# Two key-value heads on the 128 contraction rows, in the first attention of a two-layer transformer

**Profile.** How to read it: one execution, slowest core, us unless ns; L and a number is a source line. 1 busy time by engine, 2 the same in 40 slices (tenths; PEclk the granted TensorE clock), 3 DMA queues, 4 the chain that set the end, 5 groups by cost and what they waited for, 6 DMA issues and landing times.

```text
span 204.2 us, 4486 instructions; the slowest of 8 cores (202.6 to 204.2 us)
## 1 busy us (share of the span) xinstructions
PE 175.7 (86%) x1672; PEld 104.4 (51%) x1672; DVE 173.4 (85%) x351; ACT 102.3 (50%) x236; POOL 110.8 (54%) x107
## 2 busy tenths in 40 slices
PE   7568788999999297999999698779799988999794
PEld 2145652444554152444655355356455666888571
DVE  5486979978799988699787999999999999895675
ACT  2106699779888256357774731432422251525541
POOL 5465720089999999442443617940648665533110
PEclk9958999999999969999999999999999999999999
DMA  5999999970000000000000000121000120000001
GB/s 162 247 325 307 265 322 300 330 151 2 3 0 3 2 0 0 3 0 0 3 3 0 2 3 0 27 54 27 16 0 0 29 53 16 0 0 3 0 0 51
DMA packets 13684, 13.83 MB, mean 68 GB/s; under 512 B 5632, under 2 KB 12000, under 8 KB 13408
## 3 DMA queue, kind: packets, MB, share of 16 engines
q1 hardware_dynamic: 12960, 13.03, 22.1%
q10 hardware_dynamic: 704, 0.52, 1.0%
HBM read 12.24 MB, written 0.26 MB: 61 GB/s over the span
## 4 chain that ended last, share of the span: by engine, by line
DVE 40%; PE 28%; issue 8%; ACT 4%; POOL 4%; ACTq 0%; DVEq 0%; POOLq 0%
PE psum L721 5%; PE psum L708 5%; PE psum L668 5%; DVE mneg L1483 5%; DVE xn L360 3%; PE psum L902 3%; DVE area L1539 3%; DVE area L1561 2%; DVE mneg L1413 2%; PE psum L753 2%; DVE area L1559 2%; ACT area L1210 2%; DVE less L1598 2%; DVE area L1534 2%; DVE area L472 2%
## 5 line engine op out<-in xcount | busy, mean ns | idle before, releaser
L1210 ACT ACTIVATE area<-psum 128x320 f32<-128x320 f32 (+1 forms) x96 | 42.5, 496 | 19.2 <-PE psum L708 17.5
L1483 DVE TENSOR_REDUCE mneg<-psum 128x1 f16<-128x1024 f32 x31 | 36.8, 1218 | 7.4 <-PE psum L668 7.3
L708 PE MATMUL psum<-area 128*128 128x320 f16 (+1 forms) x96 | 28.5, 337 | 1.1 <-ACT area L1210 0.7
L721 PE MATMUL psum<-area 128*32 128x160 f32 (+1 forms) x512 | 22.7, 295 | 0.3 <-DVE thr L1425 0.3
L668 PE MATMUL psum<-area 128*128 128x512 f16 x62 | 19.0, 389 | 4.5 <-DVE mneg L1483 3.7
L1822 POOL TENSOR_TENSOR area<-area 128x512 f32<-128x512 f32 (+1 forms) x11 | 14.3, 1303 | 10.0 <-DVE area L1539 10.0
L721 PEld LDWEIGHTS psum<-area 128*32 128x32 f32 x512 | 12.9, 110 | 9.7 <-issue 6.3
L349 POOL TENSOR_SCALAR rstd<-mv 128x1 f32<-128x1 f32 (+2 forms) x12 | 2.8, 234 | 27.4 <-DVE mv L342 27.3
L708 PEld LDWEIGHTS psum<-area 128*128 128x128 f16 x96 | 9.1, 98 | 16.6 <-ACT area L1210 8.9
L1805 POOL TENSOR_SCALAR t<-area,thr 128x1408 f16<-128x1408 f32 (+2 forms) x4 | 12.1, 3032 | 9.6 <-DVE thr L1425 9.5
L902 PE MATMUL psum<-wo_s,area 128*128 128x256 f32 x64 | 15.1, 381 | 0.2 <-ACT area L1255 0.2
(11 more groups left out here) (143 smaller groups left out, 426.3 us busy)
## 6 DMA issues: line engine op xcount, KB each, us to landing
area<-f1w SPq DMA_DIRECT2D x2, 1024.0 KB, 16.1
wq_s<-wq SPq DMA_DIRECT2D x1, 2048.0 KB, 12.4
wo_s<-wo SPq DMA_DIRECT2D x1, 2048.0 KB, 18.1
area<-w SPq DMA_DIRECT2D x2, 704.0 KB, 10.5
area<-x_in SPq DMA_DIRECT2D x4, 256.0 KB, 7.2
area<-vals SPq DMA_DIRECT2D x32, 32.0 KB, 1.9
area<-w SPq DMA_DIRECT2D x1, 640.0 KB, 12.0
wk_s<-wk SPq DMA_DIRECT2D x1, 512.0 KB, 6.7
```

Of the source, the lines that this page charges most:

```text
L708: MM(bank(score_bank(step, part))[:, 0:heads * group_size(step)], KT[:, j, kt * P:(kt + 1) * P], q, start=True, stop=True).then_inc(st_rea ...
L721: last = MM(psum[QD * h:QD * h + QD, 7, 0:n], V0[:, kt, GJ[r][1], :], prob0[:, step % PR, h * n:(h + 1) * n], start=(kt == 0), stop=(kt == ...
L1210: act.activation(prob0[:, step % PR, part * n:(part + 1) * n], bank(score_bank(step, part))[:, 0:n], ACT.Exp, scale=float(D0) ** -0.5).the ...
L1483: dve.tensor_reduce(mneg[:, which:which + 1], psum[:, b:b + 2, :], AX.XY, ALU.max, negate=True).then_inc(max_done, 1)
```

**Timings so far.**

| | us |
|---|---|
| median of 3 runs | 207.28 (206.43 to 207.31) |
| the profiled execution's own time | 205.99 |
| its span, slowest core | 204.2 |
| TensorE busy | 175.7 (86%) |
| VectorE busy | 173.4 (85%) |
| ScalarE busy | 102.3 (50%) |
| GpSimd busy | 110.8 (54%) |

**Task.**

```python
x = x + _L0_attn_ref(_layernorm(x), Wq, Wk, Wv, Wo)      # x: (2, 1024, 256)
x = x + _L0_ffn_ref(_layernorm(x), w1, w2, w3)           # ternary weights: mean |w| first
x = x + _L1_attn_ref(_layernorm(x), wq, wk, wv, wo)
x = x + _L1_ffn_ref(_layernorm(x), w1, b1, w2, b2)       # ternary weights

def _L0_attn_ref(hidden_states, Wq, Wk, Wv, Wo):
    q, k, v = ...                      # 16, 4, 4 heads of 16
    q, k = _apply_rope(q), _apply_rope(k)
    scores = einsum('bshd,bthd->bhst', q, k) * 16 ** -0.5
    attn = softmax(scores, axis=-1)    # no mask
    return einsum('bhst,bthd->bshd', attn, v).reshape(b, s, 256) @ Wo
```

**Modification.** A head still has 64 rows, but the segments now are q as high, high, pad, low against k as high, low, pad, high; the product of the two low halves is no longer formed. The row of the negated maximum lies in the pad (row 32 of the 64). Two key-value heads lie one above the other: heads 0 and 1 in rows 0 to 63, heads 2 and 3 in rows 64 to 127, and every product for scores or maxima reads 64 rows, at row 0 or 64. The heads are taken in the order 0, 2, 1, 3, so that the maxima of the next head use the other half than the scores of this one, and the first maxima product is issued between the two score products of a step. Two heads are turned by one transpose, 10 where there were 20, and a copy out of PSUM reads 128 partitions and half the columns. The fills of rows 64 to 127 are gone. The loads of the six raw feed-forward weight pieces are issued only when x and the four small tables have landed. On VectorE, the first two pieces of the second layer's ternary weights come after the last maxima of the first group, not among them; the zeroing of wo0_s goes from GpSimd to VectorE; and the reciprocal is written to PSUM in place.

```diff
+KV_ORDER = (0, 2, 1, 3)
+PAIRS = H0 // 2
-MT = [(g, j, i) for g in range(NG) for j in range(KV0) for i in range(GQC[g] // P)]
+MT = [(g, j, i) for g in range(NG) for j in KV_ORDER for i in range(GQC[g] // P)]
+TMAX = 2 * D0
-        KT = cut(KV0 * S, F16).rearrange("p (h s) -> p h s", h=KV0)
+        KT = cut(KV0 // 2 * S, F16).rearrange("p (i s) -> p i s", i=KV0 // 2)
+        def paired(area, u, h0, h1):
+            return area[:, u % QR, h0:h1, :].rearrange("p (i e) (r d) -> p e i r d", e=2, r=4)
+        def by_half(area, u, h0, h1):
+            return area[:, u % QR, h0:h1, :].rearrange("p (e i) d -> p e i d", e=2)
+        def half_rows(j):
+            return slice(TW * (j // 2), TW * (j // 2) + TW)
+        def max_row(j):
+            return slice(TW * (j // 2) + TMAX, TW * (j // 2) + TMAX + 1)
...
+            for i in range(4):
+                e.wait_ge(xk_loaded[i], 16)
+            e.wait_ge(loaded, 16 * 3)
             loads(rawt_loaded,
...
-                    for h in range(h0, h1):
-                        last = pe.transpose(bank16(o)[0:TW, (h - h0) * P:(h - h0) * P + rows],
-                                            T16[0:rows, u % QR, h, :], id16[0:rows, 0:rows])
+                    for i in range(i0, i1):
+                        last = pe.transpose(bank16(o)[:, (i - i0) * P:(i - i0) * P + rows],
+                                            T16[0:rows, u % QR, 2 * i:2 * i + 2, :].rearrange("p e c -> p (e c)"), id16[0:rows, 0:rows])
...
+            def key_maxima(n, part):
+                kind, which, b = slots[n]
+                j = MT[which][1]
+                return MM(bank(b + part), queries(which), keys(j, part * BANK, BANK), start=True, stop=True, tile_position=(TW * (j // 2), 0))
...
-                MM(bank(score_bank(step, part))[:, 0:heads * group_size(step)], KT[:, j, kt * P:(kt + 1) * P], q,
-                   start=True, stop=True).then_inc(st_ready, 1)
+                MM(bank(score_bank(step, part))[:, 0:heads * group_size(step)], keys(j, kt * P, P), q,
+                   start=True, stop=True, tile_position=(TW * (j // 2), 0)).then_inc(st_ready, 1)
...
                 else:
                     if step + 1 < NST:
                         scores0(step + 1, 0)
+                    if beside:
+                        slot_ready(n)
+                        last = key_maxima(n, 0)
+                    if step + 1 < SB:
+                        scores0(step + 1, 1)
+                    if beside:
+                        key_maxima(n, 1).then_inc(max_ready, 1)
                     if step >= 2 and step % 2 == 0:
                         products(step - 2)
                         products(step - 1)
-                    if step + 1 < SB:
-                        scores0(step + 1, 1)
+                if n is not None and not (beside and step >= 0):
+                    slot(n)
...
             dve.memset(ones[:], 1.0).then_inc(ones_done, 1)
-            dve.memset(QTf[TW:P, :].bitcast(U32), 0).then_inc(q_zeroed, 1)
+            dve.memset(wo0_s[:], 0.0).then_inc(wo0_zeroed, 1)
...
-                dve.tensor_copy(KT[0:TW, :, u * P:(u + 1) * P],
-                                bank16(6)[0:TW, 0:4 * P].rearrange("p (h s) -> p h s", h=4)).then_inc(kT_moved, 1)
+                dve.tensor_copy(KT[:, :, u * P:(u + 1) * P],
+                                bank16(6)[:, 0:KV0 // 2 * P].rearrange("p (i s) -> p i s", i=KV0 // 2)).then_inc(kT_moved, 1)
...
             for n in range(20, 26):
                 empty(n)
-            ternary(0)
             for n in range(27, 32):
                 empty(n)
             for n in range(33, 36):
                 empty(n)
-            ternary(1)
             empty(37)
             empty(38)
+            ternary(0)
+            ternary(1)
             after_out0(0)
...
-            pool.memset(KT[TW:P, :, :].bitcast(U32), 0).then_inc(k_filled, 1)
-            pool.memset(KT[TW:TW + 1, :, :].bitcast(U32), 0x3C003C00).then_inc(k_filled, 1)
-            pool.memset(wo0_s[:], 0.0).then_inc(wo0_zeroed, 1)
+            pads = T16.rearrange("p r h d -> p (r h) d")[:, :, TMAX:TMAX + D0]
+            pool.memset(pads, 0.0).then_inc(pad_filled, 1)
+            pool.memset(T16[:, :, H0:HD0, TMAX:TMAX + 1], 1.0).then_inc(pad_filled, 1)
...
-                    q16 = T16[:, u % QR, 0:H0, :].rearrange("p h (r d) -> p h r d", r=4)
-                    pool.tensor_tensor(q16[:, :, 1:4:2, :], qk32[:, u % QR, 0:H0, :].unsqueeze(2).to_broadcast([P, H0, 2, D0]),
-                                       q16[:, :, 0:4:2, :], ALU.subtract)
+                    q16 = paired(T16, u, 0, H0)
+                    pool.tensor_tensor(q16[:, :, :, 3, :], by_half(qk32, u, 0, H0), q16[:, :, :, 0, :], ALU.subtract)
```

More of the change, by code:

```diff
@@ L49 @@
 GQC = [G0 * (b - a) for a, b in GROUPS]
-MT = [(g, j, i) for g in range(NG) for j in range(KV0) for i in range(GQC[g] // P)]
+KV_ORDER = (0, 2, 1, 3)
+PAIRS = H0 // 2
+MT = [(g, j, i) for g in range(NG) for j in KV_ORDER for i in range(GQC[g] // P)]
 NH = GQC[0] // P
-GJ = [(g, j) for g in range(NG) for j in range(KV0)]
+GJ = [(g, j) for g in range(NG) for j in KV_ORDER]
 NST = len(GJ) * NK
@@ L171, in build @@
         cut = area1()
-        QTf = cut(H0 * SO, F16)
-        QT = [QTf[:, H0 * a:H0 * b].rearrange("p (h s) -> p h s", h=H0) for a, b in GROUPS]
-        KT = cut(KV0 * S, F16).rearrange("p (h s) -> p h s", h=KV0)
+        QTf = cut(PAIRS * SO, F16)
+        QT = [QTf[:, PAIRS * a:PAIRS * b].rearrange("p (i s) -> p i s", i=PAIRS) for a, b in GROUPS]
+        KT = cut(KV0 // 2 * S, F16).rearrange("p (i s) -> p i s", i=KV0 // 2)
         V0 = cut(NK * KV0 * QD).rearrange("p (t g d) -> p t g d", t=NK, g=KV0)
@@ L187, in build @@
         osum = sb("osum", [P, GN])
-        orec = sb("orec", [P, GN])
         area3 = shared("area3", 3200)
@@ L242, in build @@
         warm_zeroed = sem("warm_zeroed")
-        q_zeroed = sem("q_zeroed")
-        k_filled = sem("k_filled")
+        pad_filled = sem("pad_filled")
         prep = sem("prep")
@@ L424, in exp_count, with head_pairs @@
             return 2 * step + part if step < SB else 2 * SB + step - SB
+        def half_rows(j):
+            return slice(TW * (j // 2), TW * (j // 2) + TW)
+        def max_row(j):
+            return slice(TW * (j // 2) + TMAX, TW * (j // 2) + TMAX + 1)
+        def head_pairs(j, first=0, n=G0):
+            return slice(G0 * (j % 2) + first, G0 * (j % 2) + first + n)
+        def paired(area, u, h0, h1):
+            return area[:, u % QR, h0:h1, :].rearrange("p (i e) (r d) -> p e i r d", e=2, r=4)
+        def by_half(area, u, h0, h1):
+            return area[:, u % QR, h0:h1, :].rearrange("p (e i) d -> p e i d", e=2)
         def score_bank(step, part=0):
@@ L588, in queries, with keys @@
                 g, j, i = MT[m]
-                return QT[g][:, G0 * j:G0 * j + G0, :].rearrange("p h s -> p (h s)")[:, i * P:(i + 1) * P]
+                return QT[g][half_rows(j), head_pairs(j), :].rearrange("p h s -> p (h s)")[:, i * P:(i + 1) * P]
+            def keys(j, first, n):
+                return KT[half_rows(j), j % 2, first:first + n]
             def half(m, second, b):
-                MM(bank(b), queries(m), KT[:, MT[m][1], second * BANK:(second + 1) * BANK], start=True, stop=True).then_inc(half_ready, 1)
+                j = MT[m][1]
+                MM(bank(b), queries(m), keys(j, second * BANK, BANK), start=True, stop=True, tile_position=(TW * (j // 2), 0)
+                   ).then_inc(half_ready, 1)
             e.wait_ge(warm_zeroed, 1)
@@ L626, in turn_qk @@
                 e.wait_ge(lo_done, u + 1)
-                groups = ((4, 0, 8, qa_ready, qa_moved), (5, 8, 16, qb_ready, qb_moved), (6, 16, 20, kT_ready, kT_moved))
-                for o, h0, h1, ready, moved in groups[0 if u < QTILES else 2:]:
+                groups = ((4, 0, 4, qa_ready, qa_moved), (5, 4, 8, qb_ready, qb_moved), (6, 8, 10, kT_ready, kT_moved))
+                for o, i0, i1, ready, moved in groups[0 if u < QTILES else 2:]:
                     rows = min(P, SO - u * P) if o < 6 else P
@@ L646, in first_half, with slot_ready @@
                 half(i, 0, half_bank(i))
-            def slot(n):
+            def slot_ready(n):
                 kind, which, b = slots[n]
@@ L662, in slot @@
                     e.wait_ge(v0_out, NK)
+            def key_maxima(n, part):
+                kind, which, b = slots[n]
+                j = MT[which][1]
+                return MM(bank(b + part), queries(which), keys(j, part * BANK, BANK), start=True, stop=True, tile_position=(TW * (j // 2), 0))
+            def slot(n):
+                slot_ready(n)
+                kind, which, b = slots[n]
                 if kind == "half":
@@ L665, in slot @@
                 elif kind == "max":
[L666 to L669, removed]
+                    key_maxima(n, 0)
+                    key_maxima(n, 1).then_inc(max_ready, 1)
                 elif kind == "row":
@@ L675, in slot @@
```

(86 more changed lines are left out.)

6 lines of the change are left out of this document (1 added, 5 removed).

**After the run.** New time over old: 1.0549, so slower.

| | before | after |
|---|---|---|
| device time, median (range), 4 runs each | 207.3 (206.43 to 208.63) | 218.84 (218.52 to 219.05) us |
| spans of the 8 cores in the profiled execution | 202.6 to 204.2 | 206.3 to 217.0 us |
| granted clock, mean by core | 0.974 to 0.983 | 0.866 to 0.909 |
| TensorE busy on the slowest core | 175.7 | 192.3 us |
| VectorE busy | 173.4 | 160.1 us |

The ratio is 1.0549, 95% interval 1.0491 to 1.0608: slower by 11.5 us.

What follows compares the result with a forecast made beforehand. The prediction took all engines as close in the attention, TensorE busiest at 14.68 of 15 us, and a waiting VectorE in the start; savings of 3.5 + 3 + 2.5 = 9 us gave 198.3 us, range 193.5 to 203.5.

Steps and rivals of the forecast that it cites:

- the sum of 3.5 + 3 + 2.5 us: Savings forecast for the start (3.5 us), the attention's paired products (3 us) and the moved ternary piece (2.5 us): 9 us.
- The way to a slower kernel: Halves run one after the other, scores wait behind unemptied maxima banks, clock falls, weight totals late: 210 us; chance 0.06.
- a dip to 0.89 behind an idle TensorE: Granted clock of the kernel before at 60 to 75 us, cited as a fall that could recur in the slower case.
- Side by side: Attention, 38.9 to 87 us: each pairing of row halves hides at most 0.27 us, some 5 over twenty; counted 3 us.
- Start: Stretch before the attention: earlier x, half the transposes, thinner copies and no query-row fill save 3.5 us.
- the raw weight loads held back until x has landed: In the start, holding back six raw weight loads should bring the blocks of x 2 to 3 us sooner.
- The copies: In the start, eight key copies and the query copies out of PSUM save about 2 us of VectorE.
- The ternary weight pieces moved behind the last maxima: At 63.25 us, moving the first piece takes 5.7 us off VectorE, behind which TensorE idled; counted 2.5 us.
- a wait of 2.36 us that ends at 87 us: VectorE's wait before 87 us, into which later ternary pieces of 0.48 and 0.76 us were said to fit.

**Why the prediction was wrong.**

Forecast were 198.3 us (193.5 to 203.5) and a chance of 0.88 of faster; measured were 218.84 us against 207.3. The step that failed is the clock: the sum of 3.5 + 3 + 2.5 us priced every stretch at the clock of before, and had no term for products over half the rows.

**The main cause: TensorE's clock, which the sum took as given.** With products over 64 rows instead of 128, the granted clock falls to 1.2 GHz between 25 and 35 us and stays there until 49 to 54 us on seven cores and until about 67 us on the slowest, though TensorE is busy for 14.00 of 14 us; before, it was at 2.4 GHz throughout that stretch. The changed kernel with 128 rows in these products, and the same number and order of them, took 204.2 to 205.8 us with the clock at 0.96: about 14 us less. The kernel before with 64 rows took 234.3 us, 26.5 us more, its clock at 0.82. The rows that it dropped held zeros but for one, so there it is not the operands' values that count. The Trainium skill, TensorE: Matmul & The Clock Gate, Part 1, says that activity releases the throttle and that the clock follows how busy the engine has been. The traces differ from that wherever busy means busy time: at 14.00 of 14 us the clock stayed low with 64 rows, and high at 13.45 of 14 us with 128.

**Where the time went, on a typical core.** In the changed kernel with the clock's first fall mended (128 rows in the products for maxima ahead of the steps, and the old order in a step) core 3 reaches its sixteenth group of products with the values at 68.89 us, where the kernel before reached it at 79.27: 10.4 us gained, more than the 9 us forecast. The changed kernel reaches it at 78.62 us, so the first fall of the clock had eaten all but 0.7 us. From there it loses 6.6 us more and ends at 210.2 us for 204.2; its clock falls a second time, from about 93 to 104 us, where before it was full. On the slowest core, 6, the first fall lasts some 15 us longer, and the core is 5.5 us behind at that same group.

**It starts with the products ahead of the steps, mostly.** With 128 rows in only the 14 maxima products before the first step, the clock of core 3 stayed full from 29 to 60 us, as on five cores of eight, and the kernel took 205.0 and 208.0 us. On the slowest core of that run it fell in the steps all the same, from about 37 to 51 us, behind a TensorE that had waited for 1.65 us. Ten of the 14 products lie in the lower half of the rows and four in the upper, and none has a product of the other half beside it; in the steps the two halves alternate and partly run at once. The kernel before with 64 rows used only one half even in its steps, and stayed at 1.2 GHz from 40 to over 100 us. That one half alone in use is what the clock does not hold under is a guess from this: it was not tried alone, and it does not explain why the changed kernel stayed at 1.2 GHz in paired steps for 11 to 16 us.

**The way to a slower kernel was named with the wrong mechanism and too small a chance.** It needed halves running one after the other and scores waiting for banks. The halves do run side by side (a scores and a maxima product both start at 63.40 us), and the clock fell ahead of the scores, in the maxima products of the start. The forecast looked at a dip to 0.89 behind an idle TensorE and took that as the only way for the clock to fall; 0.06 for slower came from that.

**Side by side, counted as 3 us: nothing, though the overlap is real.** A pairing hides 0.26 us (four products in 0.53 us, against 0.79 in the same order over 128 rows), as hoped. But at the full clock the first eleven intervals between groups of products with the values, on core 3, take 23.39 us before, 24.29 in the new order over 128 rows, 23.63 in the new order with the halves side by side, and 23.19 in the old order over 64 rows. So the overlap gives back 0.7 us of what the new order costs, and the old order is better by 0.4. The rest of what the pairings save is spent waiting: score products wait for exponentials to empty their banks, 7.7 us in 21 waits of the weight loads from 53 to 85 us. That the engines besides TensorE had room by their busy sums did not mean that none of them was waited for.

**Start, counted as 3.5 us: 3 to 4 us, right in size by luck.** On core 3 the first product for maxima starts 3.5 us earlier (28.82 to 25.32 us), while the clock is still full; with the clock mended and the old order, the first products with the values come at 37.47 us for 41.32 (medians of the cores 37.4 for 41.1). But the part for which 2 to 3 us were hoped, the raw weight loads held back until x has landed, gave nothing: the second block of x came at 8.3 us for 7.6 in the median of the cores, and at 7.6 when the loads were not held; the whole kernel was the same within its interval (219.16 us). In its place stood the vanished fill of a single row by GpSimd, 1.80 us, beside which a normalise of VectorE had taken 1.97 us in place of 0.41. The copies saved 0.13 us each for the keys and some 0.6 us for the queries, 1.6 us where 2 were said. How much of the rest the halved transposes gave was not tried.

**The ternary weight pieces moved behind the last maxima, counted as 2.5 us: more where they left, but partly given back.** Before, the four intervals between groups of products with values from 64.71 to 79.27 us took 14.56 us, against 8.5 us at the pace of the eleven ahead of them; TensorE waited for 3.66 us and its clock dipped behind that. This hole is gone in all runs with the move (8.2 to 8.7 us): some 6 us. But the forecast put the pieces into a wait of 2.36 us that ends at 87 us, and they stand behind the reduction that ends this wait. From that reduction to the first normalise it is now 6.7 us (86.34 to 93.05) for 4.2 before; TensorE waits for 1.80 us, and the clock falls there again, from about 93 to 104 us on this core. Once the start was mended this later dip (clock 0.57 from 88 to 96 us in one trace) was the largest loss left. It is there with 128 rows too, so rows are not its whole cause; on core 3 it lasts about 7 us there, and also over 64 rows with the old order and the mended start, and about 10 us in the changed kernel and its other variants.

So with the clock's first fall mended and the old order, a core's median span went from about 204 us to 199.3 to 200.9 us, and the device time from 206.8 to 203.9 us (the ratio 0.9851, under 2%), since the slowest core of eight decides and the dips do not come alike on all.

**Open:** why the paired order holds the clock down longer once it has fallen (211.8 us with the old order in one execution, 218.8 us paired; the median cores took 204.1 and 210.1 to 210.6 us), and how the clock's fall at 29 us is shared between the rows and a TensorE that was in use for only 2.63 of the 4 us ahead of it. With 128 rows and nearly as thin a stretch it did not fall; with 64 rows and TensorE busy for 4.00 of those 4 us, in the kernel before, it fell some 9 us later.

**What to carry to other kernels.**

A busy TensorE is not yet one that keeps its clock: when a change makes products cover fewer of the array's rows, look at the granted clock of that stretch on all cores before counting any saving, and keep rows in use, even zeros, where nothing runs beside them. Take a stretch's pace, not its busy sums, to see whether a faster engine is waited for; and when work is moved into a gap, look at what ends the gap and put it ahead of that. With eight cores the slowest counts, so a clock that falls at slightly different moments costs more than its mean.

**What the runs showed of the hardware.**

- In a kernel that used one half of the rows alone, products over 64 rows left the clock at 1.2 GHz with TensorE busy for 15.00 of 15 us; the same products over 128 rows, 63 of the added 64 zeros, held 2.4 GHz.
- Products over 64 rows in both halves by turns held 2.4 GHz from 54 to 90 us on seven of eight cores once the clock was up (busy 33.92 of 36 us on core 3), and on one core of another run let it fall behind a wait of 1.65 us.
- Two fp16 products in different row halves start within 0.01 us of each other and overlap: four products in 0.53 us, for 0.79 over 128 rows.
- A fill of one partition by GpSimd (1x2048 words, 1.80 us) went along with a VectorE normalise of 1.97 us in place of 0.41.
- Holding back loads that share the queues did not make the ones ahead land sooner: the second block of x was used at 8.3 us held, 7.6 before, 7.6 not held (medians of eight cores).
